# Starting the large on-chip buffers of a decoder layer at multiples of 128 bytes

## The edit

Within each phase's list the small buffers go behind the large ones, and a pad of 24 floats (96 bytes) per partition is allocated at the right edge ahead of wo and wf. No other line changes. The moved lines, without those that stay:

```diff
+EDGE = 24
 # linear attention phase
     causal = sb("a_causal", [P, P])
-    own_head = sb("a_own_head", [P, HP, DV])
     phi_q = sb("a_phi_q", [P, 2, E])
...
     att = sb("a_att", [P, HG, GROUPS, P])
+    y = sb("a_y", [P, 2, E])
+    yt_hi = sb("a_yt_hi", [P, 2, KT, P], F32R)
+    yt_lo = sb("a_yt_lo", [P, 2, KT, P], F32R)
+    x_res = sb("a_x_res", [P, 2, E])
+    x_out = sb("a_x_out", [P, 2, E])
+    own_head = sb("a_own_head", [P, HP, DV])
     kv_sum = sb("a_kv_sum", [P, 2, GROUPS // 2, DV])
     kv_prev = sb("a_kv_prev", [P, GROUPS, PV])
     no_sum = sb("a_no_sum", [P, GROUPS // 2, DV])
     den = sb("a_den", [P, HEADS])
     den_inv = sb("a_den_inv", [P, HEADS])
-    y = sb("a_y", [P, 2, E])
-    yt_hi = sb("a_yt_hi", [P, 2, KT, P], F32R)
-    yt_lo = sb("a_yt_lo", [P, 2, KT, P], F32R)
-    x_res = sb("a_x_res", [P, 2, E])
-    x_out = sb("a_x_out", [P, 2, E])
 # context phase
-    null_col = sb("c_null_col", [P, 8])
     ctx_in = sb("c_ctx_in", [P, 2, KT, P])
...
     v = sb("c_v", [P, 2, INNER])
+    null_col = sb("c_null_col", [P, 8])
 # cross attention phase
     q_sum = sb("b_q_sum", [P, 2, HEADS])
     q_inv = sb("b_q_inv", [P, 4, HEADS])
-    top = sb("b_top", [P, HEADS])
-    shift = sb("b_shift", [P, 2, HEADS])
-    total = sb("b_total", [P, 2, HEADS])
-    inv = sb("b_inv", [P, 2, HEADS])
     q_raw = sb("b_q_raw", [P, 2, 512])
...
     x_res = sb("b_x_res", [P, 2, E])
-    o_moments = sb("b_o_moments", [P, 2])
-    o_rstd = sb("b_o_rstd", [P, 1])
     o_norm = sb("b_o_norm", [P, E])
     x2 = sb("b_x2", [P, 2, E])
-    f_moments = sb("b_f_moments", [P, 2])
-    f_rstd = sb("b_f_rstd", [P, 1])
     f_norm = sb("b_f_norm", [P, E])
-    f_scale = sb("b_f_scale", [P, 3, NQ])
     f_q8 = sb("b_f_q8", [P, E], F8)
...
     y_out = sb("b_y_out", [P, 2, E])
+    top, shift, total, inv, o_moments, o_rstd, f_moments, f_rstd, f_scale  (each as above)
 # decoder_layer, ahead of wo and wf
+            keep("right_edge", [P, EDGE], side="right")
             wo_hi, wo_lo = (keep(f"wo_{half}", [P, IT, E], F32R, side="right") for half in ("hi", "lo"))
             wf_hi, wf_lo = (keep(f"wf_{half}", [P, KT, E], F32R, side="right") for half in ("hi", "lo"))
```

More of the change, by code:

```diff
@@ L1113, in cross_attention_phase @@
     y_out = sb("b_y_out", [P, 2, E])
+    top = sb("b_top", [P, HEADS])
+    shift = sb("b_shift", [P, 2, HEADS])
+    total = sb("b_total", [P, 2, HEADS])
+    inv = sb("b_inv", [P, 2, HEADS])
+    o_moments = sb("b_o_moments", [P, 2])
+    o_rstd = sb("b_o_rstd", [P, 1])
+    f_moments = sb("b_f_moments", [P, 2])
+    f_rstd = sb("b_f_rstd", [P, 1])
+    f_scale = sb("b_f_scale", [P, 3, NQ])
     prob = stage[:].rearrange("p a n -> p (a n)")[:, 0:2 * HEADS * KPAD].rearrange("p (t h n) -> p t h n", t=2, h=HEADS)
```

## What the kernel has to compute

```python
x = x + linear_attention(layernorm(x), Wq, Wk, Wv, Wp, bp)
    # q, k, v = x @ W.T; phi = elu + 1
    # y = (tril(phi_q phi_k^T) v + phi_q S_prev) / (row sums + phi_q Z_prev + 1e-6)
    # y @ Wp.T + bp
x = x + cross_attention(layernorm(x), ctx, g_norm, null_kv, Wq, Wkv, q_scale, k_scale, Wout, g_out)
    # q, k scaled to unit length per head; softmax(8 q k^T) v @ Wout; layernorm * g_out
x = x + ffn(layernorm(x), weight, bias)
    # xd, wd: input and weight rounded per block of 32; xd @ wd.T + bias
```

## The kernel as it stood

| | us |
|---|---|
| median of 3 runs | 2685.5 (2684.94 to 2686.74) |
| profiled execution, its own time | 2686.12 |
| its span | 2684.1 |
| TensorE matmuls busy | 2624.9 (98%) |
| TensorE weight loads busy (beside matmuls) | 2169.6 (81%) |
| VectorE busy | 1685.7 (63%) |
| ScalarE busy | 1459.5 (54%) |
| GpSimd busy | 1319.0 (49%) |

### Its profile

The page is one execution under the profiler, slowest core; times in us unless marked ns, Lnnn a source line. Parts: engine busy times, 40 slices in busy tenths (PEclk is TensorE's granted clock), DMA queues, the critical chain, the costliest instruction groups (busy, mean ns, idle before and its releaser), DMA issues. The chain is left out here.

```text
span 2684.1 us, 82963 instructions
## 1 busy us (share of the span) xinstructions
PE 2624.9 (98%) x31070; PEld 2169.6 (81%) x31070; DVE 1685.7 (63%) x3543; ACT 1459.5 (54%) x3844; POOL 1319.0 (49%) x1729
## 2 busy tenths in 40 slices
PE   8998999999999999998899999999999999999997
PEld 6886788888888888887788888888888888888885
DVE  4664544555544555545577777777777777777765
ACT  4333444433334434334777666766676666766662
POOL 3452221122111122213577777777777777777764
PEclk9999999999999999999999999999999999999998
DMA  5453221111122111112111111111111111111100
GB/s 162 130 154 95 75 93 64 63 63 63 63 73 68 63 63 63 63 60 66 55 43 44 55 50 50 50 35 50 50 50 39 58 50 50 50 35 50 50 25 32
DMA packets 117402, 168.35 MB, mean 63 GB/s; under 512 B 27728, under 2 KB 50768, under 8 KB 116944
## 3 DMA queue, kind: packets, MB, share of 16 engines
q1 hardware_dynamic: 117328, 167.40, 19.6%
HBM read 118.08 MB, written 49.28 MB: 62 GB/s over the span
## 5 line engine op out<-in xcount | busy, mean ns | idle before, releaser
L1407 ACT ACTIVATE stage<-bank,b_shift,b_q_inv 128x121 f32<-128x121 f32 x1024 | 450.7, 465 | 65.9 <-DVE b_shift L1565 65.9
L1280 POOL TENSOR_TENSOR stage<-stage,b_inv 128x484 f32<-128x484 f32 x256 | 259.3, 1022 | 291.7 <-DVE b_inv L1574 291.5
L380 POOL TENSOR_TENSOR a_kv_prev<-a_kv_sum,a_own_head 128x132 f32<-128x132 f32 x128 | 54.5, 446 | 704.4 <-DVE a_kv_sum L513 516.4
L1418 ACT ACTIVATE b_pt<-bank 121x512 f32<-121x512 f32 x256 | 139.6, 599 | 198.7 <-PE bank L1603 198.7
L1407 ACT ACTIVATION_READ_ACCUMULATOR stage<-bank,b_shift,b_q_inv 128x1 f32 x1024 | 222.7, 218 | 0.0
L1560 DVE TENSOR_REDUCE b_top<-bank 128x4 f32<-128x484 f32 x256 | 168.4, 658 | 74.8 <-PE bank L1623 74.7
L215 PE MATMUL bank<-wo_hi,b_ot_hi 128*128 128x512 f32 x512 | 213.9, 418 | 0.0
L1298 POOL TENSOR_TENSOR b_q_inv<-b_q_sum,half 128x16 f32<-128x16 f32 x64 | 213.7, 3339 | 0.0
L215 PE MATMUL bank<-b_wq_hi,xt_hi 128*128 128x512 f32 x512 | 211.7, 414 | 1.2 <-issue 1.2
L215 PE MATMUL bank<-wo_hi,b_ot_lo 128*128 128x512 f32 x512 | 203.2, 397 | 0.0
L215 PE MATMUL bank<-wo_lo,b_ot_hi 128*128 128x512 f32 x512 | 202.0, 394 | 0.0
(11 more groups left out here) (209 smaller groups left out, 7508.1 us busy)
## 6 DMA issues: line engine op xcount, KB each, us to landing
x_t<-in_x_cols SPq DMA_DIRECT2D x64, 256.0 KB, 2.7
x_in<-in_x SPq DMA_DIRECT2D x64, 256.0 KB, 3.0
a_x_res<-in_x SPq DMA_DIRECT2D x64, 256.0 KB, 3.4
x_scratch<-a_x_out SPq DMA_DIRECT2D x64, 256.0 KB, 2.0
x_in<-x_scratch SPq DMA_DIRECT2D x64, 256.0 KB, 2.8
b_x_res<-x_scratch SPq DMA_DIRECT2D x64, 256.0 KB, 2.9
out<-b_y_out SPq DMA_DIRECT2D x64, 256.0 KB, 2.0
values_scratch<-c_v SPq DMA_DIRECT2D x15, 512.0 KB, 2.8
```

The costliest lines, as they stand in the source:

```text
L380: pool.tensor_tensor(kv_prev[:, 2 * j:2 * j + 2].rearrange("p g (h c) -> p g h c", h=HP), kv_sum[:, j].unsqueeze(2).broadcast_to([P, 2, HP ...
L1280: pool.tensor_tensor(prob[:, t.pair, slots, 0:KEYS], prob[:, t.pair, slots, 0:KEYS], inv[:, t.pair, slots].unsqueeze(2).broadcast_to([P, 4 ...
L1407: act.activation(prob[:, t.pair, n, 0:KEYS], heads.bank(t, f"sim{g}")[:, (n - 4 * g) * KPAD:(n - 4 * g) * KPAD + KEYS], ACT.Exp, bias=shif ...
L1418: act.activation(pt[0:KEYS, 4 * j:4 * j + 4], tr.bank(t, f"pt{j}")[0:KEYS, :].rearrange("p (h c) -> p h c", h=4), ACT.Copy).then_inc(pt_do ...
```

## Timing with the edit

Change in run time: -0.32%.

| | before | after |
|---|---|---|
| median, us | 2685.5 (7 runs, 2684.04 to 2686.74) | 2676.75 (7 runs, 2675.05 to 2679.26) |
| ratio | | 0.9968, 95% interval 0.9958 to 0.9977 |
| span of the profiled execution, us | 2684.1 | 2674.4 |

The account below looks back on a forecast made before the run. The prediction took TensorE to bound the kernel, busy 2624.9 of 2684.1 us. Its terms summed to 2685.5 minus about 1 us, so 2684.5 us, range 2678 to 2689, with a 0.74 chance of staying within 0.2%.

Parts of the forecast that it names:

- TensorE bounds the kernel: Whole kernel: TensorE is busy 2624.9 of 2684.1 us, so an address helps only by shortening TensorE's own instructions.
- The pair of wo_hi (off, 418 ns) and b_wq_hi (in place, 414 ns): TensorE matmuls: going by this pair, 4 ns on 1,536 matmuls, some 6 us, would come back.
- the pair of wp_hi (in place, 424 ns) and wf_hi (off, 421 ns): TensorE matmuls: the aligned one is slower, so a few ns of spread need no address; most likely gain 0 to 2 us.
- What was counted as displaced: Buffer starts modulo 128 bytes, from summed sizes: wo and wf 32 bytes off, b_ot 64; wq to wp and b_wq aligned.
- ScalarE's copies do not depend on the place: ScalarE: the copy into b_q_raw, 64 bytes off, takes 599 ns, as does that into aligned a_yt_hi.
- what ScalarE or VectorE won would not reach the end: VectorE and ScalarE idle 37% and 46% of the span, so nearly nothing of shorter work there reaches the end.
- b_kt loses its place: Buffer b_kt loses its alignment while its staging buffer gains it; no separate size given.
- The other side: wo and b_wq matmuls: collisions add 3 ns on each of 3,072, giving 2694 us; chance 0.07 of slower by over 0.2%.
- The sum of the predicted terms: Whole kernel: 2685.5 minus about 1 us, predicted as 2684.5 us.

## Afterwards

### Why the prediction missed

The main cause of the measured gain of 8.75 us is the place of the streamed weights wo and wf, which stood 96 bytes past a multiple of 128: with a pad of 96 bytes at the right edge as the only change the kernel took 2677.92 us against 2685.17, 7.25 us less, and its cross attention phase, which issues the 2,304 matmuls with those weights, 1417.5 us in place of 1425.0. With the small buffers already behind the large ones, the same pad is worth 5.8 us (2682.58 to 2676.75 us). The rest is the stationary blocks of the context phase, 32 bytes past a multiple of 128 before: with them and the buffer that they are split from put in place, and nothing else moved onto a multiple, the kernel took 3.5 us less and the context phase 183.7 us in place of 188.5.

- *TensorE bounds the kernel, and an address can help only by making its own instructions shorter.* Right. TensorE's busy time fell by 7.8 us of the 9.8 us by which the span fell, and VectorE's rose by 6.8 us at no cost that shows.
- *The pair of wo_hi (off, 418 ns) and b_wq_hi (in place, 414 ns) would give some 6 us, but the pair of wp_hi (in place, 424 ns) and wf_hi (off, 421 ns) points the other way, so most likely 0 to 2 us come back.* This is the step that failed: a term taken as 0 to 2 us was mis-sized. It measured 7.25 us, 3.1 ns for each of 2,304 matmuls. The 6 us of the first pair lie near that by luck: they leave out wf's 768 matmuls, and two groups with different stationary blocks and neighbours differ by as many nanoseconds as the effect has. After the change wf_hi and wp_hi, both in place, still stand at 419 and 421 ns, and b_wq_hi went from 414 to 415 with no change of its own, so the two pairs could neither show nor refute it. The mean duration of overlapping matmuls was also the wrong quantity. In one group under two addresses, start to start, the effect can be seen, if not in every group (wk_hi with xt_hi went from 249 to 255 ns at an unchanged address): for wo_lo 233 ns before, 234 with the lists moved and no pad, 228 after and 228 with the pad alone (worked out from the starts of all 512 matmuls); for wf_lo 235, 239, 229 and 230.
- *What was counted as displaced: wo and wf by 32 bytes, b_ot by 64.* wo and wf stood 96 bytes past a multiple of 128, which is 32 short of the next. The context blocks c_ctx_hi and c_ctx_lo were left out, though the diff takes a 32-byte buffer from ahead of them. That term was taken as 0. It measured 3.5 us with the context blocks moved alone, 2.6 us with all lists moved, and 1.2 us where the lists moved on top of the pad; in this last pair the context phase itself still became 3.3 us shorter (188.2 to 184.9 us).
- *ScalarE's copies do not depend on the place, and what ScalarE or VectorE won would not reach the end.* The copy into b_q_raw took 599 ns both 64 bytes off and in place. Right for this copy; both engines were busy longer in all after the change, and the kernel was faster.
- *b_kt loses its place.* Its matmuls keep a mean of 280 ns and stand 63.5 ns apart before and after, so that cost nothing that shows.
- *The other side, new places colliding for 3 ns more on 3,072 matmuls.* The cross attention phase, which has these matmuls, became 6.3 us shorter, so no such cost is seen in it. A loss of about that size for one matmul does come from another change: with the stationary blocks of both later phases put 32 bytes off the kernel took 2695.22 us, some 18 us more than after.
- The sum of the predicted terms was 1 us; the two that were measured apart are 7.25 and 2.6 us (3.5 in the other run of the context term).

What makes a matmul slower with an operand off the multiple stays open. The runs show that moving the streamed weights alone costs or gives time, and that moving the stationary blocks alone does too. They do not show whether each operand's own place counts or the place of the two relative to each other: in each of the costs measured here for 96 and for 32 bytes one operand of the two stood an odd multiple of 32 bytes off and the other an even one or none, and no kernel put both operands of a 512-column matmul 32 bytes off. Nor was it tried why the linear attention phase gained nothing when its phi and att buffers, operands of matmuls with at most 128 columns, went from 32 bytes off onto a multiple of 128: its stretch took 1060.8 us before and 1061.1 us after.

### What to carry to other kernels

In a kernel bound by back-to-back float32 matmuls of 512 columns, list the start of each streamed and each stationary buffer modulo 64 and 128 bytes, and put the small buffers behind the large ones: it costs no instruction, and 2 to 5 ns a matmul hung on it here, for weights that stream and for blocks that load. Judge an effect this small (7.5 of 1425 us, 0.5%) by the length of the phase with the address as the only difference (here the cross attention phase took 1417.5 to 1418.7 us in the three kernels that moved wo and wf and put no operand of their 512-column matmuls off its place, and 1425.0 to 1425.9 us in the three that left wo and wf where they were), and never by two groups that differ in their address and in all else. Allocation from the right edge needs its own look, since its remainder comes from the end of the memory and not from the list.

### What the runs showed of the hardware

- The streamed float32 operand: at 96 bytes past a multiple of 128 it cost 7.25 us over 2,304 matmuls (3.1 ns each), at 32 bytes past some 9 us over 4,608 (2.0 ns each). At 64 bytes past, 5.9 us came back where a multiple of 128 gave 7.25.
- The stationary block at 32 bytes past cost some 18 us over 6,912 loads (2.6 ns each) in the two later phases, and 2.6 to 3.5 us over 720 loads in the context phase (3.6 to 4.9 ns each). b_ot at 64 bytes past cost nothing that shows: cross attention took 1425.0 us with it and 1425.3 us without while wo stood off, 1417.5 and 1418.7 us with wo in place.
- Durations of weight loads did not show it: the load of wo_hi's and wo_lo's partner took 189 and 190 ns in the kernel before with b_ot 64 bytes off, and xt's loads beside b_wq 188 to 189 ns; with b_ot in place they took 188 to 189 and 188 to 190 ns. It appears in the distance between matmuls.
- By the Trainium skill (SBUF — State Buffer, Operand start alignment) a float32 operand may start at any multiple of 4 bytes, and the page calls that a matter of legality, not speed. Every start here keeps to it, and among these legal starts the time of this kernel ranged from 2676.75 to 2695.22 us.
- VectorE's scaling into x_t in the cross attention phase took 861 ns before and 929 after, 887 with the pad alone and 862 with the lists alone, at unchanged addresses of x_in and x_t; that into b_f_norm 568, 601, 607 and 565 ns. The two buffers of the first never moved, so their place is not the cause. With the stationary blocks 32 bytes off, where the pad is in place too but TensorE is slower, the two took 846 and 574 ns, so the pad by itself is not the cause either; what makes these instructions longer was not tried.
